# Moving the PSUM copies of turned queries and keys from ScalarE to VectorE in a fused attention and mixture-of-experts kernel

## What was changed

In the main bodies the four copies of a round from PSUM are issued by VectorE in place of ScalarE: the first behind the copy of the turned layer-norm rows (`hTA`), the second ahead of the splitting of the queries and keys of the next tile (`split_qk`), the third behind it, and the fourth behind the layer-norm statistics. The bodies ahead of the main ones keep them on ScalarE.

```diff
@@ scalar engine, body
                     nc.scalar.activation(EX[:, n % EXN, :], psS[n % 2][:].rearrange("p h q -> p (h q)"), ACT.Exp,
                                          scale=SCALE).then_inc(b_exp, 1)
-                    if w.turn is not None and j in (3, 11, 13, 15):
-                        turned(w.turn, (3, 11, 13, 15).index(j))
@@ vector engine
+            def turned(t, i):
+                dve.wait_ge(t_ps, 4 * t + i + 1)
+                q, part = i % 2, i // 2
+                dst = (KT, QT)[q][:, t // TPB % 2, 4 * part:4 * part + 4, t % TPB * P:(t % TPB + 1) * P]
+                nc.vector.tensor_copy(dst, psM[1][:].rearrange("p (n t) -> p n t", n=4)).then_inc(t_copy, 1)
+
             def body(w):
+                turn = w.turn if w.main else None
...
                     ins.then_inc(a_hT, 1)
+                if turn is not None:
+                    turned(turn, 0)
...
                 split_group(4)
+                if turn is not None:
+                    turned(turn, 1)
                 if w.rope is not None:
...
                     split_qk(w.rope)
                 split_group(5)
+                if turn is not None:
+                    turned(turn, 2)
                 if d is not None:
                     dve.wait_ge(c_h2T_ps, d + 1)
                     nc.vector.tensor_copy(h2T[:].rearrange("p k t -> p (k t)"), psM[0][:, 0:D]).then_inc(c_h2T, 1)
...
                     variance(a_step, t, bnA, mvA, dfA)
                 split_group(6)
+                if turn is not None:
+                    turned(turn, 3)
```

## The program it belongs to

```python
h = layernorm(x) * (1 + ca) + sa                 # x: 4 x 1024 x 256, f32
x = x + ga * attention(h)
h = layernorm(x) * (1 + cb) + sb
x = x + gb * experts(h)                          # 8 experts, top 2

def attention(tokens):                           # 16 heads of 16
    q, k, v = split(tokens @ qkv_w.T + qkv_b)
    q, k = rotate(q), rotate(k)
    q, k = q / max(norm(q), 1e-12), k / max(norm(k), 1e-12)
    attn = softmax(q @ k.T * 16 ** -0.5)
    return (attn @ v) @ out_w.T + out_b
```

## Where the time went without the edit

| what | value |
|---|---|
| median of 3 runs | 1592.85 us (1592.28 to 1595.9) |
| the profiled execution, its own time | 1592.92 us |
| its span in the trace | 1590.7 us |
| granted TensorE clock, mean | 0.919 of full speed |
| PE busy | 1341.6 us (84%) |
| ACT busy | 1019.5 us (64%) |
| DVE busy | 947.1 us (60%) |
| POOL busy | 589.9 us (37%) |

### One profiled run, no edit

How to read it: one execution, slowest core, us unless ns; L and a number is a source line. 1 busy time by engine, 2 the same in 40 slices (tenths; PEclk the granted TensorE clock), 3 DMA queues, 4 the chain that set the end, 5 groups by cost and what they waited for, 6 DMA issues and landing times. The chain is left out here.

```text
span 1590.7 us, 32059 instructions
## 1 busy us (share of the span) xinstructions
PE 1341.6 (84%) x12332; PEld 886.9 (56%) x12332; DVE 947.1 (60%) x1725; ACT 1019.5 (64%) x1227; POOL 589.9 (37%) x625
## 2 busy tenths in 40 slices
PE   4545999999999999999742499999999999999950
PEld 2222333344444444333421388888888888888840
DVE  3555444455555554222439677777777778777738
ACT  1224888888888888999201466666666666667622
POOL 0002555666677666111323322323222222323114
PEclk9677999999999999999755699999999999999985
DMA  4000000000000000000115366666756575667536
GB/s 145 11 10 7 8 8 8 15 25 28 28 28 28 28 20 23 21 25 28 44 57 197 141 229 229 223 238 210 252 199 242 208 253 205 241 221 233 171 110 227
DMA packets 108676, 183.79 MB, mean 116 GB/s; under 512 B 7716, under 2 KB 82468, under 8 KB 108584
## 3 DMA queue, kind: packets, MB, share of 16 engines
q1 hardware_dynamic: 101096, 162.06, 29.4%
q0 software_dynamic: 7488, 20.46, 4.0%
HBM read 159.66 MB, written 22.83 MB: 115 GB/s over the span
## 5 line engine op out<-in xcount | busy, mean ns | idle before, releaser
L327 ACT ACTIVATE EX<-psS 128x1024 f32<-128x1024 f32 x512 | 506.3, 1049 | 88.6 <-PE psS L630 78.7
L1261 PE MATMUL psG<-xh,wh 128*128 128x256 f16 x1248 | 340.9, 273 | 3.7 <-issue 2.3
L1261 PE MATMUL psG<-xh,wl 128*128 128x256 f16 x1248 | 340.8, 273 | 0.0
L1261 PE MATMUL psG<-xl,wh 128*128 128x256 f16 x1248 | 340.8, 273 | 0.0
L658 PE MATMUL psO<-EX,V 128*17 128x256 f32 x4096 | 271.5, 383 | 0.0
L1142 DVE SCALAR_TENSOR_TENSOR wl<-wf,wh 128x2048 f16<-128x2048 f32 x117 | 266.8, 2281 | 0.0
L630 PE MATMUL psS<-QT,KT 64*128 64x512 f16 x1024 | 198.0, 388 | 35.4 <-ACT EX L327 23.4
L934 ACT ACTIVATE wh<-wf 128x2048 f16<-128x2048 f32 x117 | 223.7, 1912 | 0.0
L955 ACT ACTIVATE sg<-psG 128x512 f32<-128x512 f32 x156 | 93.1, 597 | 175.2 <-PE psG L1261 175.2
L1245 PE MATMUL psY<-wh,hh 128*128 128x256 f16 x624 | 170.2, 273 | 3.0 <-issue 3.0
L1245 PE MATMUL psY<-wl,hh 128*128 128x256 f16 x624 | 170.1, 273 | 0.0
(11 more groups left out here) (189 smaller groups left out, 1868.7 us busy)
## 6 DMA issues: line engine op xcount, KB each, us to landing
wf<-w SPq DMA_DIRECT2D x117, 1024.0 KB, 8.2
wf<-ys_dram SPq DMA_DIRECT2D x16, 512.0 KB, 6.0
xA<-x SPq DMA_DIRECT2D x32, 128.0 KB, 2.1
xC<-x SPq DMA_DIRECT2D x32, 128.0 KB, 2.2
x_dram<-x SPq DMA_DIRECT2D x32, 128.0 KB, 1.7
h_dram<-h SPq DMA_DIRECT2D x32, 128.0 KB, 1.7
X<-x_dram SPq DMA_DIRECT2D x1, 4096.0 KB, 14.7
y<-X SPq DMA_DIRECT2D x8, 512.0 KB, 3.5
```

Source lines behind the costliest of these rows:

```text
L327: nc.scalar.activation(EX[:, n % EXN, :], psS[n % 2][:].rearrange("p h q -> p (h q)"), ACT.Exp, scale=SCALE).then_inc(b_exp, 1)
L1261: mm = nc.tensor.matmul(psG[p % 2][:, g, n, :], (wh, wl)[a][:, u, n, k * F + f * P:k * F + (f + 1) * P], (xh, xl)[b][:, u, k, :], start=(k ...
```

## Forecast, written ahead of the run

TensorE was taken to set the pace in the attention bodies. A stall of about 1.2 us less relieved waits, net about +0.2 us a body, taken as 25 x 0.15, about +3.5 us, gave 1596 us, range 1586 to 1606.

## On the chip

New time over old: 0.9956, so close to no change.

The changed kernel takes 1586.17 us (median of 8 runs, 1582.7 to 1589.68) against 1592.59 us before in the same comparison: ratio 0.9956, with a 95% interval of 0.9944 to 0.9968. It is faster by 0.44%.

What follows compares the result with a forecast made beforehand.

Steps and rivals of the forecast that it cites:

- The stall: At the fourth turn of a main body, TensorE stands about 1.2 us for the third copy, behind GpSimd's power and the split.
- What the stall takes away again: Behind the fourth turn, waits the copies caused fall away: 0.62 us at 245.42 and some 0.3 us ahead of it.
- +0.2 us a body: Estimated net loss per body: the stall of about 1.2 us less the waits that fall away behind it.
- The late bodies: Bodies with layer-norm and projection work: smaller stall, but two other copies in the same VectorE queue, so balance alike.
- 0.15 us a body: Loss per body multiplied over the 25 bodies that carry the four copies, giving about +3.5 us.
- The ceiling of 20 us: Most that freeing ScalarE could give back: 0.8 us of matmul waits for exponentials a body, over twenty-five bodies.
- The way named to the other side: TensorE arrives at the fourth turn late enough anyway, the stall hides, half of 20 us comes back: about 1583 us.

## Afterwards

### Why the prediction was wrong

The change was forecast to make the kernel slower, 1596 us from 1592.85; it made it faster, 1586.17 us from 1592.59 (ratio 0.9956, 0.9944 to 0.9968).

**The main cause.** The copies took ScalarE's time in the steps where TensorE's next score matmuls wait for an exponential, and that time came back. When ScalarE was given idle copies of the same size in the old places, the changed kernel rose from 1586 to 1598.3 us. (It ends 5.5 us above the kernel before; 3.3 us of this lie in one body, in which the granted clock fell.) Most of what could have come back was kept by a stall: the third copy stands behind the split of the next tile in VectorE's order, and TensorE waits 1.27 us for it in an early body (one without output projection), 0.29 us in a late one. With that copy alone back on ScalarE the kernel took 1573.2 us. The 6.4 us measured is what is left.

**The stall: forecast well.** It was to come at the fourth turn, because the copy follows GpSimd's power of 5.45 us and the split, and to last 1.2 us; the timeline of the changed kernel shows 1.27. Measured from the turning of `OT`, the attention output of the body before, which TensorE turns once in each body, the fourth round came 1.04 us later than before.

**What the stall takes away again: the step that failed.** The prediction subtracted 0.62 us and "some 0.3 us", waits that it put down to the copies, from the stall of 1.2 us, and so got "+0.2 us a body". (The subtraction gives 0.28; it was rounded to 0.2 and multiplied as 0.15.) The stretch behind the fourth turn, up to the next turning of `OT`, became shorter by 1.16 us early (9.56 to 8.40) and not by 0.92, while the stretch ahead of it grew by 1.04, so that the balance is -0.12. The stall and what comes back behind it were treated as separate things. They are not: while TensorE stands, ScalarE goes on with exponentials, and TensorE then finds them ready. With ScalarE loaded by idle copies of the same size, 0.97 us of the 1.16 still came back (9.56 to 8.59); the stall cost 19.63 - 19.56 = 0.07 us. Only 0.19 us of an early body is relief of ScalarE, and it is enough to turn the sign.

**The late bodies: taken for alike, not worked out, and the larger part of the miss.** For those with output projection and layer norm the prediction said that "the balance should be alike", since the second copy and the copy of the turned h2 stand in the same VectorE queue. A wait for the copy of h2 is there, but it is small, 0.17 us a body on TensorE's weight loads. The stretch up to the fourth round grew by only 0.29 us, while the stretch behind it shrank by 0.56 (9.84 to 9.28); with ScalarE loaded by the idle copies it shrank by 0.22, so 0.34 us of a late body is relief of ScalarE. Thirteen such bodies at 0.27 to 0.28 us are 3.6 of the 4.5 us by which the traces of the main bodies differ. Against the 0.15 us a body that was multiplied, they make 5.5 us of the miss, and the seven early ones 1.9. One body went the other way: the one that splits the last tile took 21.07 us in place of 19.68.

**The ceiling of 20 us: near what the runs show.** It came from the matmuls' own waits for the exponential, 16.8 us in 430. The weight loads that go ahead of those matmuls wait too (PEld is TensorE's loading of weights). In the kernel before, 190 to 600 us, the waits of TensorE's weight loads and of its matmuls:

```profile
PEld psS L630 <- ACT EX L327: 57.0, 113, 0.9
...
PE psS L630 <- ACT EX L327: 15.6, 34, 0.6
```

and in the same stretch with the third copy back on ScalarE:

```profile
PEld psS L644 <- ACT EX L327: 29.4, 65, 0.8
...
PE psS L644 <- ACT EX L327: 1.8, 8, 0.2
```

The row of the weight loads fell by 27.6 us and that of the matmuls by 13.8; the twenty-one bodies of about this stretch (174 to 600 us in the kernel before) became 17.7 us shorter together. So as a measure of the lost time the matmuls' row was too low, and the weight loads' row by more too high. The Trainium skill, in Perfetto Trace Analysis, "Identifying the Most-Contended Engine", says that the busy share of matmuls is not a good measure of how close a kernel is to its limit (the roofline), because pipelined instructions look smaller in the trace, and names the busy share of the weight loads among the measures to take instead; for the waits of this case the matmuls' row, 13.8 us, was the nearer to the 17.7. With only three of the four copies moved, 1592.8 - 1573.2 = 19.6 us were gained, about the supposed ceiling; what all four would give without the stall no run shows.

**The way named to the other side.** It was that TensorE would come late enough to the fourth turn for the stall to hide, at 1583 us. The time came near that, by another way: TensorE came early and stood, and the standing was paid back behind it.

**What stays open.** The 31 bodies, measured from one turning of `OT` to the next, explain 4.5 us. The two profiled executions differ by another 1.2 us ahead of them, of which 0.9 lie in the first main bodies, whose copies were moved too, and by about 2 us behind them, where no instruction was changed. Single traces do not settle whether these 2 us are more than the spread of the runs, which is 7 us for the changed kernel. In the stretches that no edit touched, the traces of the five kernels differ by up to 2.9 us ahead of the main bodies and 3.6 us behind them, so part of what a whole kernel's time shows is not its edit: the kernel with the third copy alone on VectorE is 4.2 us faster than before, and 3.2 us of this lie in the 31 bodies.

### What to carry to other kernels

A new wait on the pacing engine is not a cost to be added: ask what the other engines do meanwhile, and follow the engine to the same point of the next round; in this kernel a stall of about 1 us in an early body cost 0.07 us while ScalarE had its old load, and 0.74 us once three copies were off it. When work moves to an engine that runs in order, look at what stands ahead of it there: three of the four copies gained 19.6 us, and the remaining one, behind a split that waits for GpSimd, gave 13 of them back. Read TensorE's lost time from the waits of its matmuls, and check it against the length of a body: the waits of the weight loads fell by 27.6 us where 17.7 were gained.

### What the runs showed of the hardware

The same copy of 128x512 from PSUM to f16 takes 584 ns on ScalarE and 682 ns on VectorE (medians over the copies into `KT`); in the tile's view of the changed kernel, which has both (min/median/max ns):

```profile
L499 DVE CAST KT<-psM x50: 677/682/693, 149.3 to 641.6; 128x512 f16<-128x512 f32 x50
L292 ACT CAST KT<-psM x14: 582/584/586, 44.1 to 134.9; 128x512 f16<-128x512 f32 x14
```

The Trainium skill, in VectorE: DVE Perf Modes, "Specifications", has ScalarE closer to PSUM and VectorE closer to SBUF; these two rows, of a copy that reads PSUM, agree with the first half.

The body that splits the last tile lost more than its stall. In the changed kernel TensorE stood for 2.31 us there, and the granted clock fell, as the timeline and the table by stretches (us, busy of each engine, clock) show:

```profile
624.69 0.40 PE L683 MATMUL psM<-idn,QK 128*128 128x128 f16 x4 [2.31 <-DVE KT L499]
...
625.94 1.62 PE L672 MATMUL psO<-EX,V 128*17 128x256 f32 x16
```

```profile
614.00:624.00 10.00, 8.38 (x94) 3.43 (x92) 6.50 (x17) 8.14 (x9) 7.47 (x4) 1.00 0.04 15
624.00:630.00 6.00, 5.29 (x46) 1.91 (x46) 2.07 (x6) 2.87 (x3) 1.46 (x2) 0.72 0.16 46
...
634.00:644.00 10.00, 10.00 (x110) 4.79 (x108) 4.47 (x14) 8.75 (x10) 1.43 (x3) 1.00 0.04 15
```

The mean of 0.72 lies between the two levels of 1.2 and 2.4 GHz; the 16 value matmuls took 1.62 us in place of 1.06, and from 634 us on the clock was full again. In the kernel before, TensorE waited 1.72 us in the same body, for the copy of the turned h2, and the clock stayed at 1.00. The third copy is not needed for such a fall: with it back on ScalarE, TensorE waited 1.80 us in this body for the copy of the turned h2, the mean clock was 0.74 from 610 to 616 us, and the body took 20.47 us in place of 19.68. So the one long stall cost time beyond itself; in the early bodies, with their stalls of 1.27 us, the clock stayed at full speed.
